# A mixture of experts with stationary weights, and weight sets fetched only where the expert changes

## The edit

- The weights become the stationary operand and 256 tokens the moving one; a tile is 256 tokens wide. gate/up come out with the inner width on the partitions, so the product needs no transpose; the down result of a routed tile is turned by VectorE (32 x 32 blocks). x is turned by VectorE too, once for the shared tiles (`xT_all` stays in SBUF) and per tile for the routed ones.
- `wset` is fetched in 9 pieces; the index of a step that does not start an expert lies outside the table, and the bounds check drops those rows. All 47 x 9 indirect DMAs are still issued.
- Piece 6 (the first half of down, 5632 columns) of all 16 experts is copied ahead from float32 to bf16 in HBM, during the shared steps.
- Tokens are gathered by 8 indirect DMAs per tile, in rows of 256 features; their index table is built by one-hot matmuls instead of the scatter.
- The layer norm works on four groups with VectorE transposes, and the first shared tile is interleaved with it. The gate matmul has its weights stationary. At the end four buffers take turns, and 4 pieces of the last shared set are loaded early into memory of their own.

```diff
-N0 = 8
-NR = 47
-BLK = ((0, 8192), (8192, 8192), (16384, 6144), (22528, 11264))
-SUB = [[(o, min(2048, n - o)) for o in range(0, n, 2048)] for _, n in BLK]
+TB = 8
+NT = 32 * TB
+M0 = L // NSH                                  # 8
+NR = (K * L - E) // NT + E                     # 47
+GIC = (2, 2, 2, 2, 2, 1)
+PIECE = [(4096 * k, 2048 * GIC[k]) for k in range(NG)] + [
+    (WDO, 5632), (WDO + 5632, 2816), (WDO + 8448, 2816)]
+AHEAD = (6,)
...
 # gpsimd
-                        gpsimd.indirect_dma_start(
-                            out=dst, out_offset=None, in_=w_d[b][j][:, :],
-                            in_offset=bass.IndirectOffsetOnAxis(
-                                ap=ldidx[:, n - N0:n - N0 + 1], axis=0)
-                        ).then_inc(s_ld[b], 16)
+            for n, (b, e) in enumerate((b, e) for b in AHEAD for e in range(E)):
+                gpsimd.wait_ge(s_u, NG + n + 1)
+                gpsimd.dma_start(out=wb_d[b][e * 128:(e + 1) * 128, :],
+                                 in_=w_d[b][e * 128:(e + 1) * 128, :]).then_inc(s_ahead, 16)
...
+            def gather(r, tb):
+                if tb == 0 and r >= 3:
+                    gpsimd.wait_ge(s_xT, r - 2)
+                gpsimd.indirect_dma_start(
+                    out=xg[r % 3][:, tb * 256:(tb + 1) * 256], out_offset=None,
+                    in_=xq_d, ...
+            for r in range(NR):
+                for b, (o, w) in enumerate(PIECE):
+                    piece_used(M0 + r - 1, b)
+                    if r == 0 and b == AHEAD[0]:
+                        gpsimd.wait_ge(s_ahead, 16 * E * len(AHEAD))
                     gpsimd.indirect_dma_start(
+                        out=wset[:, o:o + w], out_offset=None,
+                        in_=(wb_d if b in AHEAD else w_d)[b][:, :],
+                        in_offset=bass.IndirectOffsetOnAxis(
+                            ap=ldidx[:, r:r + 1], axis=0),
+                        bounds_check=rows_end, oob_is_err=False
+                    ).then_inc(s_ld[b], 16)
+                    if b < TB and r + 2 < NR:
+                        gather(r + 2, b)
...
 # tensor, gate and up
-                        ins = tensor.matmul(
-                            ps[k % 2][:, 0:w], xgT[t][:, hc * 128:(hc + 1) * 128],
-                            wset[:, o:o + w], start=(hc == 0), stop=(hc == HC - 1))
+                for q in range(GIC[k]):
+                    o = (2 * k + q) * 2048 + up * 1024
+                    for hb in range(HC):
                         ins = tensor.matmul(
+                            ps[:, q * n:(q + 1) * n],
+                            w[:, o + hb * 128:o + (hb + 1) * 128],
+                            right_x(m, hb), start=(hb == 0), stop=(hb == HC - 1))
...
 # vector: which row of the table a step fetches
-                done(vector.tensor_tensor(v3(le, 16), t_b, i_b, ALU.is_le))
+                done(vector.tensor_tensor(v3(le, 16), t_b, i_b, ALU.is_equal))
+                done(vector.tensor_tensor(v3(le, 16), v3(le, 16),
+                                          bc_c("rows", NR, 16), ALU.mult))
...
+            def turn_x(r):
+                vector.wait_ge(*x_landed(r))
+                vector.transpose(
+                    xT[r % 2].ap().rearrange("p (h b t) -> p b h t", h=HC, t=32),
+                    xg[r % 3].ap().rearrange("p (b h t) -> p b h t", h=HC, t=32)
+                ).then_inc(s_xT, 1)
+            def turn_y(m, j):
...
+                vector.transpose(
+                    bass.AP(ysb[m % 2], 64 * j,
+                            [[2 * H, 128], [32, 2], [256, TB], [1, 32]]),
+                    ps_y[u % 3][:, 0:2 * NT].rearrange(
+                        "p (q b t) -> p q b t", q=2, t=32)).then_inc(s_ye, 1)
```

More of the change, by code:

```diff
@@ L55 @@
 NCF = _o
+CR = {}
+_o = 0
+for _nm, _w in (("bias", 16), ("iota", NR), ("iok", 16), ("l16", 256),
+                ("rev4", 4), ("rev16", 16), ("rows", 16), ("pcol", 1)):
+    CR[_nm] = _o
+    _o += _w
+NCR = _o
 SMALL = ("steps", "Sv", "rS", "alpha", "m12", "m21", "m22", "ap2", "det", "beta",
          "rbeta", "n11", "n12", "n21", "n22", "sig2", "s1", "s2", "gr", "ar")
[L60 to L63, removed]
+PFM = 2
+BU_AT = {mi: n for n, mi in enumerate(
+    [(1, 0), (1, 1), (1, 2), (2, 0), (2, 1)] + [(m, i) for m in (3, 4) for i in range(3)]
+    + [(6, 0), (6, 1), (6, 2), (7, 0), (7, 1)])}
+TABM = 5
+HJ = HI // 2
+WSM = M0 + 1
+CHM = M0 + 5
+SIDE = 7
+PAIRS = ([], [(1, 0), (3, 1)], [(1, 2), (3, 3), (5, 4)], [(1, 5), (3, 6), (5, 7)]) + tuple(
+    [(2, 2 * i), (5, 2 * i + 1)] for i in range(4, M0))
+PAIRS_IN = {t: i for i, jobs in enumerate(PAIRS) for _, t in jobs}
+GATES = {0: (1, 3), 1: (1, 5), 2: (2, 3), 3: (2, 5), 4: (3, 1), 5: (3, 3)}
+LASTS = {0: (1, 4), 1: (2, 0), 2: (2, 4), 3: (3, 0), 4: (3, 1), 5: (3, 4)}
+for _t in range(6, NTT - 2):
+    GATES[_t] = LASTS[_t] = (_t // 2 + 1, _t % 2)
 def build_nc():
@@ L114, in build_nc @@
     wset = R.put("wset", S, BF16)
[L116 to L124, removed]
+    xT_all = R.put("xT_all", HC * L, BF16)
     cf = R.put("cf_sb", NCF, F32)
-    cb = R.put("cb_sb", 384, BF16)
-    tokid = R.put("tokid", NTT, I32)
-    idx_tok = R.put("idx_tok", 96, I32)
+    cr = R.put("cr_sb", NCR, F32)
+    cb = R.put("cb_sb", 512, BF16)
+    idx4 = R.put("idx4", HI, I32)
     slot_i = R.put("slot_i", 64, I32)
@@ L139, in build_nc @@
     xl1 = R.put("xl1", 4, F32)
[L140 to L143, removed]
+    stat = R.put("stat", 128, F32)
+    mean = R.put("mean", 64, F32)
+    rstd = R.put("rstd", 64, F32)
+    var = R.put("var", 16, F32)
+    var_h = R.put("var_h", 16, I32)
+    mn2 = R.put("mn2", 16, F32)
     ident = cf[:, CF["ident"]:CF["ident"] + 128]
     tril = cf[:, CF["tril"]:CF["tril"] + 128]
-    identb = cb[:, 0:128]
-    before = cb[:, 128:256]
-    onesb = cb[:, 256:384]
+    before = cb[:, 0:128]
+    onesb = cb[:, 128:256]
+    row_of = [cb[0:64, 256 + 128 * i:384 + 128 * i] for i in range(2)]
     U0 = R.pos
@@ L168, in build_nc @@
     bu_sb = at("bu_sb", 512, F32, G0 + 8192)
-    dA = at("dA", 516, F32, U0)
-    dB = at("dB", 516, F32, U0 + 2080)
+    dA = at("dA", 256, F32, U0 + 12288)
+    dB = at("dB", 256, F32, U0 + 13312)
     wcm = at("wcm", 1024, F32, G0 + 8192 + 2048)
[L173 to L191, removed]
@@ L206, in build_nc @@
-    sf = [RF.put(f"sf{i}", H, BF16) for i in range(2)]
-    acc = [RF.put(f"acc{i}", H, F32) for i in range(2)]
+    Z0 = R.pos
+    score = R.put("score", 256, F32)
+    sfc = R.put("sfc", 256, F32)
+    p6 = R.put("p6", 384, F32)
+    gs = R.put("gs", 64, F32)
+    gone = [R.put(f"gone{i}", 64, F32) for i in range(2)]
+    tmp = R.put("tmp", 256, F32)
+    cand = R.put("cand", 256, F32)
+    oh = [R.put(f"oh{k}", 256, F32) for k in range(K)]
+    mx = R.put("mx", 16, F32)
+    mx2 = R.put("mx2", 16, F32)
@@ new lines, in build_nc @@
+    sel = R.put("sel", 272, BF16)
+    slot = R.put("slot", 256, F32)
+    nE = R.put("nE", 16, F32)
+    cE = R.put("cE", 16, F32)
+    tE = R.put("tE", 16, F32)
+    den = R.put("den", 16, F32)
+    slotf = R.put("slotf", 64, F32)
+    lo_i = R.put("lo_i", 64, I32)
+    hi_i = R.put("hi_i", 64, I32)
+    hif = R.put("hif", 64, F32)
+    iotah = R.put("iotah", HJ, F32)
+    tab_sb = R.put("tab_sb", 2 * HJ, BF16)
+    nr_ = R.put("nr", NR, F32)
+    le = R.put("le", NR * 16, F32)
+    X0 = R.pos
@@ new lines, in build_nc @@
+    xg = [R.put(f"xg{i}", TB * 256, BF16) for i in range(3)]
+    xT = [R.put(f"xT{i}", HC * NT, BF16) for i in range(2)]
+    ysb = [R.put(f"ysb{i}", 2 * H, F32) for i in range(2)]
+    hot_p = at("hot_p", 64 * 64, BF16, Z0)
+    hot_t = at("hot_t", 64 * 64, BF16, U0)
+    hot_x = at("hot_x", 54 * HJ, BF16, X0)
+    hot_d = at("hot_d", 10 * HJ, BF16, U0 + 8192)
+    Z1 = R.pos
+    sil = [R.put(f"sil{i}", 512, F32) for i in range(2)]
+    act = R.put("act", IC * NSH, BF16)
+    assert Z0 + 49152 + 4096 <= Z1
@@ L208, in build_nc @@
+    RF = Region(U0 + 32768, Z1)
+    sf, acc, xo = [], [], []
+    for i in range(4):
+        sf.append(RF.put(f"sf{i}", H, BF16))
+        acc.append(RF.put(f"acc{i}", H, F32))
+        xo.append(RF.put(f"xo{i}", H, F32))
+        assert i != 1 or RF.pos <= X0
     sg = [RF.put(f"sg{i}", H, F32) for i in range(2)]
@@ L280, in build_nc, with rec_stage, routed, width @@
     s_x2b = sem("s_x2b")
-    s_yc = sem("s_yc")
+    s_pairs = sem("s_pairs")
     s_fs = sem("s_fs")
     s_ot = sem("s_ot")
-    def rec_stage(n, place):
-        r = n - CH0
-        if r < 0 or r >= 2 * NCH:
-            return None
[L291 to L323, removed]
+    def rec_stage(m, i):
+        r = 3 * (m - CHM) + i
+        if m < CHM or r >= 6 * NCH:
+            return None
+        return r // 6, r % 6
+    def routed(m):
+        return M0 <= m < M1
+    def width(m):
+        return NT if routed(m) else NSH
+    def piece_in(m, b):
+        if m < M0:
+            return s_ld[b], 16
+        return s_ld[b], 16 * (min(m, M1) - M0 + 2)
+    def unit_out(u):
+        if u < 4 * M0:
```

(228 more changed lines are left out.)

1031 lines of the change are left out of this document (505 added, 526 removed).

## What the kernel has to compute

```
xn  = layernorm(x)                              # 8 x 2048 x 1024
s   = damped linear oscillator over time        # Bu = xn B; 2x2 recurrence; C; + xn * D
score = sigmoid(xn @ gate_w.T)                  # 16 experts, groups of 4
idx, w = best 4 experts of the best 2 groups    # w: their scores, normalised
y   = sum_k w_k * down_e(silu(xn gate_e) * (xn up_e))   # e = idx_k, inner width 1408
    + the same with 2 shared experts of width 1408      # every token
out = x + s * silu(y)
```

## Where the time went without the edit

| | |
|---|---|
| time, median of 3 runs | 3632.15 us (3626.41 to 3668.64) |
| the profiled execution's span, slowest core | 3634.3 us (cores: 3538.1 to 3634.3) |
| TensorE busy | 2417.4 us, 67% |
| VectorE, ScalarE, GpSimd busy | 876.9, 412.3, 1004.9 us |
| chain of waits | DMA 47% (`wset<-w,ldidx` 44%), PE 30%, DVE 7%, POOL 6% |
| DMA | 612.39 MB, of it 484.28 by software queue; HBM read 957.36 MB |

### One profiled run, no edit

One profiled execution on the slowest core, in us unless ns is written; L12 is line 12 of the kernel. 1 busy time (PEld: TensorE's weight loads), 2 busy tenths in 40 slices (PEclk: granted clock), 3 DMA queues, 4 the chain that ended last, 5 costly groups with the idle time before them and its releaser, 6 DMA issues.

```text
span 3634.3 us, 34465 instructions; the slowest of 8 cores (3538.1 to 3634.3 us)
## 1 busy us (share of the span) xinstructions
PE 2417.4 (67%) x12391; PEld 1225.1 (34%) x12391; DVE 876.9 (24%) x1674; ACT 412.3 (11%) x735; POOL 1004.9 (28%) x1062
## 2 busy tenths in 40 slices
PE   5954986566767666665767666665657565665887
PEld 5622443232333233332333333332323222232443
DVE  4422221122222222222212221222111111113656
ACT  3200111010101010110101010010101000000111
POOL 1042032232323232332323232332323232321221
PEclk7776998787878788888878887888878787887999
DMA  9200269999999999999999999999999999997655
GB/s 218 78 24 27 82 125 184 174 187 180 178 181 181 180 184 179 187 190 181 179 183 183 180 189 181 179 189 172 186 169 185 167 170 167 172 182 198 217 197 173
DMA packets 184818, 612.39 MB, mean 169 GB/s; under 512 B 23248, under 2 KB 24400, under 8 KB 184656
## 3 DMA queue, kind: packets, MB, share of 16 engines
q0 software_dynamic: 140304, 484.28, 79.2%
q1 hardware_dynamic: 44352, 125.91, 9.8%
HBM read 957.36 MB, written 78.73 MB: 285 GB/s over the span
## 4 chain that ended last, share of the span: by engine, by line
DMA 47%; PE 30%; DVE 7%; POOL 6%; issue 5%; another core or an unknown queue 3%; ACT 1%; SPq 0%; DVEq 0%; ACTq 0%; POOLq 0%
DMA wset<-w,ldidx 44%; PE ps_y L603 19%; POOL wset L495 6%; PE ps_g L580 4%; PE ps_u L580 4%; DVE acc L1261 2%; DMA xn<-xnb 1%; PE ps_t L564 1%; DMA yk<-ys,slot_i 1%; PE ps_t L554 1%; PE ps_y L525 1%; PE ps_s L655 1%; DMA xs<-x 0%; PE ps_s L632 0%
## 5 line engine op out<-in xcount | busy, mean ns | idle before, releaser
L580 PE MATMUL ps_g<-wset,xgT 128*128 128x512 bf16 x3024 | 1155.0, 382 | 233.7 <-DMA wset<-w,ldidx 192.3
L495 POOL DMA_INDIRECT wset<-w,ldidx x799 | 759.3, 950 | 1903.2 <-PE ps_u L580 1443.5
L603 PE MATMUL ps_y<-wset,actT 128*128 128x512 bf16 x2772 | 786.9, 441 | 732.7 <-DMA wset<-w,ldidx 636.8
L580 PE MATMUL ps_u<-wset,xgT 128*128 128x512 bf16 x3024 | 1152.3, 381 | 3.7 <-issue 3.6
L603 PEld LDWEIGHTS ps_y<-wset,actT 128*128 128x128 bf16 x2772 | 291.8, 110 | 1104.0 <-issue 907.5
L1162 DVE TENSOR_TENSOR act<-sil,ps_u 128x512 bf16<-128x512 f32 x378 | 242.9, 643 | 1329.8 <-ACT sil L755 1066.3
L580 PEld LDWEIGHTS ps_g<-wset,xgT 128*128 128x128 bf16 x3024 | 309.9, 102 | 567.1 <-issue 312.6
L580 PEld LDWEIGHTS ps_u<-wset,xgT 128*128 128x128 bf16 x3024 | 308.7, 102 | 323.1 <-issue 66.2
L755 ACT ACTIVATE sil<-ps_g 128x512 f32<-128x512 f32 x378 | 211.7, 561 | 1636.0 <-PE ps_u L580 1296.4
L1169 DVE COPY actT<-ps_t 128x512 bf16<-128x512 bf16 x378 | 150.6, 398 | 844.4 <-PE ps_t L564 802.4
L564 PE MATMUL ps_t<-cb_sb,act 128*128 128x128 bf16 x1386 | 149.6, 230 | 191.9 <-DVE actT L1169 130.2
(11 more groups left out here) (197 smaller groups left out, 803.6 us busy)
## 6 DMA issues: line engine op xcount, KB each, us to landing
ys<-ysb SPq DMA_DIRECT2D x94, 512.0 KB
wset<-w POOLq DMA_DIRECT2D x32, 512.0 KB, 28.3
wset<-w,ldidx POOLq DMA_INDIRECT x799
xs<-x SPq DMA_DIRECT2D x16, 512.0 KB, 12.2
xt<-xn SPq DMA_DIRECT2D x32, 256.0 KB
y<-ysb SPq DMA_DIRECT2D x16, 512.0 KB
acc<-y SPq DMA_DIRECT2D x16, 512.0 KB, 3.4
xo<-x SPq DMA_DIRECT2D x16, 512.0 KB, 4.5
```

The costliest lines, as they stand in the source:

```text
L495: gpsimd.indirect_dma_start(out=dst, out_offset=None, in_=w_d[b][j][:, :], in_offset=bass.IndirectOffsetOnAxis(ap=ldidx[:, n - N0:n - N0 + ...
L580: ins = tensor.matmul(ps[k % 2][:, 0:w], xgT[t][:, hc * 128:(hc + 1) * 128], wset[:, o:o + w], start=(hc == 0), stop=(hc == HC - 1))
L603: ins = tensor.matmul(ps_y[h][:, :], actT[t][:, ic * 128:(ic + 1) * 128], wset[:, o:o + 512], start=(ic == 0), stop=(ic == IC - 1))
```

## On the chip

The edit saved 35.6% of the run time.

| | before | after |
|---|---|---|
| time, median | 3650.39 us (3626.41 to 3678.86, 4 runs) | 2355.29 us (2333.28 to 2542.42, 4 runs) |
| the profiled execution's span, slowest core | 3634.3 us | 2364.9 us (cores: 2273.7 to 2364.9) |
| TensorE busy | 2417.4 us, 67% | 2036.3 us, 86% |
| VectorE, ScalarE, GpSimd busy | 876.9, 412.3, 1004.9 us | 950.1, 300.5, 929.5 us |
| DMA, of it by software queue | 612.39 MB, 484.28 | 359.57 MB, 243.47 |

The ratio to before is 0.6442 (95% interval 0.6367 to 0.6516). In some executions of every kernel here the cores of one die (0 to 3, or 4 to 7) run at a lower clock and the time is some per cent longer, as in the one of 2542.42 us, and the ratios leave these out.

The account below looks back on a forecast made before the run. The prediction took the routed stage's weight-load queue as the bound, then TensorE after the change. 3632 - 1415 (routed stage) - 110 (start) - 60 (end) + 170 (given back) = 2217; forecast 2,220 us, range 2,110 to 2,400.

Parts of the forecast that it names:

- The queue sets the pace before: Routed stage before the change: weight loads set the pace, 58.4 us per pair of 128-token tiles, at DMA share 1.03.
- 28.3 us for a tile bound by TensorE: Routed stage after the change: TensorE sets the pace, 28.3 us per 256 tokens, 47 tiles 1330 us against 2745.
- 170 us given back in the routed stage: Routed stage losses: 100 us waiting for weights, 6 on each of 16 experts, and about 70 us from a lowered clock.
- The start loses most of its idle TensorE, about 110 us less: Start: most idle TensorE time (49 of 70 us in 270 to 340) and a transpose per tile go, about 110 us.
- 60 us less at the end: End of the kernel, TensorE already busy 84.54 of 100 us: the change saves about 60 us there.
- The other side, skipped fetches that are not free: Routed stage: skipped fetches and eight small gathers make each step 62 us or more, about 3,720 us whole; slower: chance 0.02.

## Looking back

### Why it came out so

The main cause of the gain is that 31 of 47 weight fetches became empty. Put back alone, in the otherwise changed kernel, they gave 3481.54 us instead of 2355.29, with 57.0 us per tile and a DMA share of 1.02. Put alone into the kernel before, the skip brought the routed stage of core 0 from 2750 to 1834 us (39.0 us a step, clock 0.93 instead of 0.81). The stationary weights and what comes with them were worth some 76 us of core 0's routed stage (2750 to 2674 us) while all tiles fetched, and 346 us (1834 to 1488 us on core 0) once the queue no longer set the pace.

The forecast was 2,220 us (2,110 to 2,400), added up from a shorter routed stage, start and end. Point by point:

- **The queue sets the pace before: right.** The prediction read it from a DMA share of 1.03 and 58.4 us per pair of tiles. The bytes confirm the new regime: 612.39 MB before, 344.49 MB with the skip alone, 268 MB less, which is 31 sets of 128 x 33,792 bf16.
- **28.3 us for a tile bound by TensorE: right, 28.8 measured** on core 0. Halving the moving width to 256 columns cost next to nothing: 16 matmuls in 1.75 us, 109.4 ns each, against 216 ns for 512 columns (8 in 1.73 us), each with a weight load of 98 ns beside it. The Trainium skill ("TensorE: Matmul & The Clock Gate", section "Back-to-back issue gap") gives N / 2.4 + 2.5 ns at full clock as the gap of an isolated matmul, 109.2 for 256 columns; the stream of matmuls and weight loads in this trace keeps the same pace.
- **170 us given back in the routed stage: the right order, the wrong parts.** 47 x 28.8 is 1354 us; the slowest core took 1573, core 0 1488. The recurrence, 2.6 us more in each of 32 tiles, is 83 us of that and was no term of the sum. That leaves 51 us on core 0 and 136 us on core 3, where 100 for waits and 70 for the clock were predicted. Waits for weights are 38 us of it on core 0 and 66 us on core 3. The clock was 1.00 in core 0's routed stage and 0.98 in core 3's, so the 70 us for it were too much (0.02 x 1550 us, at most about 31 us by an estimate from that 0.98). A further part on core 3 is neither: seven surplus tiles without a wait for weights took 222 us instead of 202, and the cause of that stays open.
- **The start loses most of its idle TensorE, about 110 us less: this step failed.** It went from 512 to 516 us on the slowest cores. The idle time that the prediction read (49 of 70 us on core 5) belongs to a standstill of cores 4 to 7 alone, whose cause is open; cores 0 to 3 reached their routed stage at 424 to 429 us, and the change made that 516 to 520. The reasoning took the layer norm's new order and the idle time it could fill, and overlooked that the copy of 16 pieces from float32 to bf16 (1408 KB written each) now fills all DMA engines from 135 us on. Each Bu tile must be in HBM before ScalarE writes the next. Six of these 256 KB stores then took 19 to 66 us each (about 2 us without the copies), with ScalarE's silu, VectorE's product and TensorE's down behind them. Without the copies the routed stage began at 374 us instead of 519, within 9 us on all eight cores, so the standstill is gone and the slowest cores would have gained 138 us, more than the 110 predicted; with the copies but without the Bu stores at 407 us, at the same DMA share of 1.00. So 112 of the 145 us are delay by that one dependence, and not a lack of bandwidth for the rest of the work. The Trainium skill ("DMA: Bandwidth & Descriptors", section "Issuing engines are not separate DMA queues") says that DMAs started from different engines run on the same 16 DMA engines and interleave; the trace agrees, as the stores issued by SyncE go from about 2 us to 19 to 66 us under GpSimd's copies.
- **The bf16 piece pays in the routed stage, and less than it costs.** The prediction had no term for making it. It shortens the stage by 54 to 61 us (1548 us without copies, 1494 and 1487 with them, first to last tile) and delays it by 145. Left out, the kernel took 2265.92 us, a ratio of 0.6186 against 0.6442.
- **60 us less at the end: 94 measured** (370 to 276 us). It was not taken apart; four buffers in turn, the early pieces and the shorter tile all act there.
- **The other side, skipped fetches that are not free:** ruled out. Surplus tiles, with all nine indirect DMAs issued and skipped, take 28.8 us on core 0 and at most 35.3 on core 3, where that side had 62 or more. GpSimd still spends about 1 us on each DMA, which is hidden.

That the total fell inside the range is in part luck, as the errors partly cancelled. The start took 114 us more than predicted, the routed stage on the slowest core 66 us more, the end 34 us less: together 146 of the 148 us by which the profiled 2364.9 us exceed the predicted sum of 2,217.

### What to carry to other kernels

When a full queue sets the pace, first ask which of its bytes are fetched again for nothing; improvements of the compute side show mostly after that (here 76 us of the routed stage before it, 346 after). A transfer moved into an idle stretch is not free there: look for small stores or loads on which an in-order engine waits in that stretch, and give those a second buffer, or space the big transfers, before taking the early work on. Here neither the second buffer for Bu nor the spacing was tried. Compare the stages on every core and not only on the slowest: here a start that seemed unchanged (512 and 516 us) was a standstill gone from four cores and a new delay on all eight.

### What the hardware showed that was not expected

- An indirect DMA whose rows all lie outside the bounds still takes GpSimd 1.0 us and keeps its packets: 184,818 packets both with and without the skip in the old kernel, but 90,704 of them under 512 B instead of 23,248. The page's HBM read figure does not follow (957.36 MB and 957.37 MB), so skipped fetches are read from the DMA bytes.
- Beside casting copies from HBM to HBM a 256 KB store took 19 to 66 us instead of about 2, at only 116 to 120 GB/s and a DMA share of 0.98 to 1.01; in the routed stage 202 GB/s went at a share of 0.86. Without the copies ScalarE never waited for such a store (core 5).
- A weight load of 98 ns into all 128 rows is hidden behind every matmul of 256 columns: the pair repeats after 109.4 ns.
- In the kernel before, TensorE was busy for 70.8 of 80 us on core 0 and for 4.6 on core 5, in the same stretch (240 to 320 us) of the same execution, with the DMA share at 0.02 on core 5.
